# A fused decoder layer on eight cores: ternary weight passes of the gate and up matrices moved and reformed on ScalarE

### Which function is being tuned?

```python
def weight_quant(w):
    scale = jnp.clip(jnp.mean(jnp.abs(w)), EPS)
    return jnp.clip(jnp.round(w / scale), -1.0, 1.0) * scale
def h_bitlinear(x, w):
    return jnp.einsum('bsh,oh->bso', act_quant(fwht(x)), weight_quant(w))
# ffn(h): gate = h_bitlinear(h, w_gate); up = h_bitlinear(h, w_up)
#         h_bitlinear(silu(gate) * up, w_down)
x = x + self_attention(layernorm(x), wq, wk, wv, wo)
x = x + cross_attention(layernorm(x), ctx, seg, W_kvc, W_dq, W_uq, W_qr, W_uk, W_kr, W_uv, W_o)
x = x + ffn(layernorm(x))
```

### Which lines change?

The three gate sign passes that stood among the exponentials now stand behind them. Two gate magnitude passes, not one, stand ahead of the exponentials. The up matrix is rounded as the others are: one magnitude pass on ACT, a scaling on DVE, a sign pass on ACT; its quarters are loaded behind the last weighing. The banks of the maxima start one pair further. The warm-up has four more products.

```diff
-MAX_JOBS = [(4 * (n // 8) + 2 * (n % 2), n % 8 // 2, 2 + 2 * (n % 3)) for n in range(32)]
+MAX_JOBS = [(4 * (n // 8) + 2 * (n % 2), n % 8 // 2, 2 + 2 * ((n + 1) % 3)) for n in range(32)]
-SUMS_AT = [3, 7, 11]
-SIGNS_AT = [23, 26, 29]
+SUMS_AT = [6, 10]
@@ loads
             load("in_wqr0", (wqr0[:, :], wqr[0:P, :]))
-            load_ffn(1, (0, 1, 2))
             sp.wait_ge(sems["pv"], 4 * KC)
             sp.wait_ge(sems["den"], KC)
             load("in_wqr1", (wqr1[:, :], wqr[P:2 * P, :]))
-            load_ffn(1, (3,))
-            sp.wait_ge(sems["st_ps"], 2 * H)
             load("in_rope_x", (ropex_sb[:, :, :], rope_cross))
+            load_ffn(1)
             load_ffn(2)
@@ PE
-            warm_up(12, 7)
+            warm_up(16, 7)
-                if j == 10:
+                if j == 12:
                     sum_weights(0)
@@ ACT
-                elif n == 30:
-                    magnitudes(0, 0)
+                elif n in (24, 28):
+                    magnitudes(0, n // 4 - 6)
             for j in range(2 * H):
                 exponentials(j)
...
                 if j in SUMS_AT:
-                    magnitudes(0, 1 + SUMS_AT.index(j))
-                elif j in SIGNS_AT:
-                    rounded_signs(0, SIGNS_AT.index(j))
+                    magnitudes(0, 2 + SUMS_AT.index(j))
+            rounded_signs(0, 0)
             act.wait_ge(sems["st_ps"], 2 * H)
             act.wait_ge(sems["in_wqr0"], 16)
             act.copy(wqr_hi[0][:, :], wqr0[:, :]).then_inc(sems["wqr_hi"], 1)
+            rounded_signs(0, 1)
+            rounded_signs(0, 2)
+            act.wait_ge(sems["in_wqr1"], 16)
+            act.copy(wqr_hi[1][:, :], wqr1[:, :]).then_inc(sems["wqr_hi"], 1)
             rounded_signs(0, 3)
             act.wait_ge(sems["pv"], 4 * KC)
             act.wait_ge(sems["den"], KC)
-            signs_and_sums(1, 0)
-            act.wait_ge(sems["in_wqr1"], 16)
-            act.copy(wqr_hi[1][:, :], wqr1[:, :]).then_inc(sems["wqr_hi"], 1)
-            signs_and_sums(1, 1)
-            signs_and_sums(1, 2)
+            magnitudes(1, 0)
+            magnitudes(1, 1)
+            magnitudes(1, 2)
...
-                    signs_and_sums(1, 3)
+                    magnitudes(1, 3)
...
             for p in range(HP):
                 act.copy(vp_hi[:, p, :], vp[:, p, :]).then_inc(sems["vp_hi"], 1)
+                if p == 3:
+                    rounded_signs(1, 0)
+                    rounded_signs(1, 1)
             act.wait_ge(sems["den"], KC)
+            rounded_signs(1, 2)
+            cross_exp(0)
+            rounded_signs(1, 3)
             magnitudes(2, 0)
-            cross_exp(0)
+            cross_exp(1)
             magnitudes(2, 1)
-            cross_exp(1)
             magnitudes(2, 2)
             cross_evacuate(0)
@@ DVE
             for quarter in range(2):
-                ternary(1, quarter)
+                scaled(1, quarter)
             mask_and_centre(0)
             rotate_queries(1)
+            scaled(1, 2)
+            scaled(1, 3)
             denominators(0)
-            ternary(1, 2)
             mask_and_centre(1)
             denominators(1)
-            ternary(1, 3)
             cross_low(0)
```

More of the change, by code:

```diff
@@ L88 @@
 kv_ps kv kr_ps kr kd kT_ps kT vT_ps vT ak_ps ak ak_twice vo_ps vo
-signs magic wabs gate_threshold wtot_ps wtot scaled gated ternary downed
+magic wabs gate_threshold wtot_ps wtot scaled gated ternary downed
 smax_ps smax nms nmt_ps nmt st_ps probs low_sum high_sum pv den at wo_ps x1
@@ L904, in high_parts @@
                     act.copy(parts_of[j][:, odd, :], rot[:, 2 * odd, :]).then_inc(sems["rope_h"], 1)
[L906 to L918, removed]
             def magnitudes(n, quarter):
@@ L928, in rounded_signs @@
             def rounded_signs(n, quarter):
-                act.wait_ge(sems["scaled"], 2 * n + quarter + 1)
+                act.wait_ge(sems["scaled"], 4 * n + quarter + 1)
                 if quarter == 0:
@@ L936, in rounded_signs @@
                 act.activation(w, wst[:, cols], ACT.Sign, bias=unmagic[:, :], saturate=False
[L937 to L941, removed]
+                               ).then_inc(sems[("gated", "ternary", "downed")[n]], 1)
             def values(t):
@@ L1220, in thresholds @@
                     return
[L1221 to L1224, removed]
+                step(dve.reciprocal(wthr[:, n:n + 1], wsc[:, n:n + 1]))
                 settle()
[L1227 to L1232, removed]
             def scaled(n, quarter):
```

### Where does the old version spend its time?

One profiled execution on the slowest core, in us unless ns is written; L12 is line 12 of the kernel. 1 busy time (PEld: TensorE's weight loads), 2 busy tenths in 40 slices (PEclk: granted clock), 3 DMA queues, 4 the chain that ended last, 5 costly groups with the idle time before them and its releaser, 6 DMA issues.

```text
span 310.6 us, 5150 instructions; the slowest of 8 cores (303.5 to 310.6 us)
## 1 busy us (share of the span) xinstructions
PE 281.8 (91%) x2032; PEld 210.1 (68%) x2032; DVE 239.6 (77%) x360; ACT 164.8 (53%) x207; POOL 109.0 (35%) x101
## 2 busy tenths in 40 slices
PE   7899759999899899799999998898999999797986
PEld 6788648785432323234699998787789999695554
DVE  2699517989947698745666998998976779999993
ACT  2641301212488776998787232443757634657661
POOL 2338400001001054322645954424100666685500
PEclk9999969999979999999999999999999999999999
DMA  6999999969995010597000703300000000000002
GB/s 175 243 327 160 193 206 158 224 176 280 338 339 168 0 69 2 164 349 299 2 1 2 267 5 135 135 2 0 0 3 2 3 0 2 2 2 0 35 2 101
DMA packets 14168, 35.50 MB, mean 114 GB/s; under 512 B 1760, under 2 KB 2656, under 8 KB 12864
## 3 DMA queue, kind: packets, MB, share of 16 engines
q1 hardware_dynamic: 13488, 34.05, 40.0%
q0 software_dynamic: 656, 1.11, 1.2%
HBM read 29.07 MB, written 1.05 MB: 97 GB/s over the span
## 4 chain that ended last, share of the span: by engine, by line
PE 36%; DVE 15%; issue 4%; ACT 4%; POOL 3%; DVEq 0%; ACTq 0%
PE ps L700 7%; PE ps L571 4%; PE ps L602 3%; PE ps L712 3%; PE ps L587 2%; DVE f2s L1462 2%; PE ps L597 1%; PE ps L596 1%; PE ps L595 1%; POOL ex L1729 1%; PE ps L562 1%; PE ps L545 1%; PE ps L740 1%; PE ps L532 1%; PE ps L638 1%
## 5 line engine op out<-in xcount | busy, mean ns | idle before, releaser
L1263 DVE TENSOR_REDUCE negmax<-ps 128x2 f32<-128x1024 f32 x32 | 38.0, 1219 | 10.9 <-PE ps L514 9.6
L960 ACT ACTIVATE pt<-ps 128x1024 f32<-128x1024 f32 x32 | 30.9, 1023 | 8.4 <-PE ps L532 8.2
L514 PE MATMUL ps<-ks,qs 96*128 96x512 f32 x64 | 24.5, 468 | 5.6 <-issue 5.6
L532 PE MATMUL ps<-qs,ks 98*128 98x512 f32 x64 | 21.7, 445 | 3.9 <-ACT pt L960 2.2
L532 PEld LDWEIGHTS ps<-qs,ks 98*128 98x128 f32 x64 | 10.5, 194 | 21.2 <-ACT pt L960 15.0
L1692 POOL DMA_DIRECT2D qs<-rows x4 | 2.3, 588 | 58.6 <-ACT rows L951 58.6
L1007 ACT ACTIVATE sgate<-sg 128x512 f32<-128x512 f32 x16 | 10.1, 628 | 19.4 <-DVE sg L1412 19.3
L700 PE MATMUL ps<-fqT,up_w 128*128 128x128 bf16 x256 | 16.9, 219 | 3.0 <-DVE hid L1423 3.0
L712 PE MATMUL ps<-had_sb,hid 128*128 128x128 f32 x128 | 17.8, 282 | 1.1 <-ACT hx L1014 1.1
L1704 POOL TENSOR_SCALAR wst<-wst,wthr 128x2048 f32<-128x2048 f32 x4 | 9.8, 2466 | 23.9 <-DVE wthr L1219 14.2
L545 PE MATMUL ps<-pt,vw 128*32 128x512 f32 x128 | 17.9, 632 | 0.0
(11 more groups left out here) (202 smaller groups left out, 785.6 us busy)
## 6 DMA issues: line engine op xcount, KB each, us to landing
wox_sb<-in_wox SPq DMA_DIRECT2D x8, 512.0 KB, 13.0
wst<-in_gateT SPq DMA_DIRECT2D x4, 1024.0 KB, 14.0
wst<-in_upT SPq DMA_DIRECT2D x4, 1024.0 KB, 7.0
wst<-in_downT SPq DMA_DIRECT2D x4, 1024.0 KB, 5.3
qs<-parts SPq DMA_DIRECT2D x24, 128.0 KB, 12.8
wuqT_sb<-in_wuqT SPq DMA_DIRECT2D x2, 768.0 KB, 18.5
ks<-parts SPq DMA_DIRECT2D x12, 128.0 KB, 12.6
xcur<-in_x SPq DMA_DIRECT2D x4, 256.0 KB, 4.8
```

Of the source, the lines that this page charges most:

```text
L514: mm = pe.matmul(ps[:, b0 + u, :], qs[0:96, h + u, t * P:(t + 1) * P], ks[0:96, h // 2, :], start=True, stop=True)
L532: mm = pe.matmul(ps[:, b0 + u, :], ks[0:98, pair, kt * P:(kt + 1) * P], qs[0:98, 2 * pair + u, :], start=True, stop=True)
L960: act.activation(pt[j % 8][:, :], ps[:, b0:b0 + 2, :].rearrange("p b q -> p (b q)"), ACT.Exp, scale=SELF_SCALE).then_inc(sems["probs"], 1)
L1263: dve.tensor_reduce(negmax[:, t, h:h + 2], ps[:, b0:b0 + 2, :], AX.X, ALU.max, negate=True).then_inc(sems["smax"], 1)
```

### What were the times without the change?

| what | value |
|---|---|
| three timed runs, us | 310.17, 322.78, 336.04 |
| median, us | 322.78 |
| the profiled execution, us | 312.42 |
| its span on the slowest core, us | 310.6 |
| spans of the eight cores, us | 303.5 to 310.6 |
| PE, DVE, ACT, POOL busy, share of the span | 91%, 77%, 53%, 35% |
| share of the chain that ended last: PE, DVE, ACT, POOL | 36%, 15%, 4%, 3% |

### Did it help?

The kernel now needs 3.9% more time.

The changed kernel is slower: the ratio to the kernel before is 1.0394, with a 95% interval of 1.0345 to 1.0442. Its runs took 320.04 to 323.56 us (median 322.37); the kernel before, measured beside it, had a median of 311.71 and a lowest time of 309.17 us. The ratio compares fast executions alone, and two of the six of the kernel before, 322.78 and 336.04 us, were slow ones.

The account below looks back on a forecast made before the run. PE was taken to bound the kernel nearly everywhere. The terms -3 - 0.5 + 1.5 + 2 summed to 0 us, giving 310.5 us against the fastest run of 310.2, with a range of 304 to 320 us.

Parts of the forecast that it names:

- The late up loads cost 1.5 us: Behind the last weighing: up quarters issued there land late, their magnitude pass delays the copy of the transposes; 1.5 us lost.
- Taking the gate sign passes out of the exponentials gives 3 us: Slice from 124 us: moving three gate sign passes of 2.00 us behind the exponentials returns PE's idle time, about 3 us.
- The late first cross exponential costs 2 us: Cross attention: third up sign pass precedes the first cross exponential, so DVE's sums start 4.3 us later; 2 us lost.
- The bank order gives 0.5 us: Banks of the maxima: first score pair is freed one maximum earlier, at most 1.2 us, counted as 0.5 gained.
- The rival: Up loads in time, PE otherwise busy during late cross exponential: gain about 4 us, 303 us; over 2% faster, chance 0.24.

### Why was the prediction wrong?

It forecast no change, 310.5 us with a range up to 320, and the kernel took 322.4 us, 3.9% more. The main cause of the outcome is that the loads of the up matrix arrive after PE needs ACT. ACT's magnitude passes over them stand in its stream ahead of the copies of the transposes, and on the slowest core ACT stood waiting for DMA while PE waited for ACT for 4.80 us. On the median core the copy comes 4.1 us later for it and the stretch behind the copy is 1.5 us longer, together 5.6 of the 9.6 us that its span grew. With nothing but these passes moved behind the copies, on a second chip, PE's wait was 0.0 us on every profiled core at full clock (a mean granted clock of 0.95 and over), and the two stretches were 5.6 us shorter than in the measured result and 2.9 us shorter than in the changed kernel on that chip. Over all executions there the median core at full clock went from 317.6 to 308.9 us; in the profiled ones, what goes beyond the two stretches lies where the kernels are alike. Point by point:

- "The late up loads cost 1.5 us." This step failed. The mechanism was right and the term was mis-sized: 5.6 us. The forecast took a landing time of 7 us and 350 GB/s from a schedule in which the loads were spread over 14 us. All issued within 7 us, behind 1 MB of cross attention weights and tables, they took 12.8 us, at 212 GB/s from 136 to 144 us and 306 from 144 to 152 on the slowest core, and the first was issued at 136.6 us only. The third magnitude pass ended at 155.2 us there, not at 151. Why the rate stayed under 350 GB/s was not tried.
- The products that PE does after a wait were not in the sum at all. Behind its 4.80 us without work the granted clock was 0.62 from 152 to 160 us, and 32 products took 6.18 us instead of 3.57. In the kernel with the passes behind the copies it was 1.00 there. This is the 1.5 us of the median core.
- "Taking the gate sign passes out of the exponentials gives 3 us." This step failed as well, by more than the first. The slice that the 3 us were read from had at most 30% of 7.77 us idle, 2.3 us. From the first exponential to the last, ACT took as long as before (51.5 and 51.4 us), and PE started its projection 1.8 us later behind it, so PE took 55.2 us for this part instead of 53.5: a loss of 1.7 us. The change has another part there that the forecast left unpriced, the new places of the gate magnitude passes. Their price was measured at a clock of 0.90 only: with the sign passes back among the exponentials the stage took 55.2 us, with them behind it 52.9 to 53.4, and with the magnitude passes at their old places as well 48.1. So the sign passes gave some 2 us on ACT there, of which 0.5 to 1.0 us reached the start of PE's projection, and the new places cost 4.8 us; that they cost the like at full clock is inferred, not shown.
- "The late first cross exponential costs 2 us." Right in mechanism and nearly in size: the stretch with it grew by 3.4 us, and the next one gave back 1.0 us. With the scalings and the sign pass out of its way the stretch took 31.0 us instead of 33.1.
- "The bank order gives 0.5 us." The size was right where nothing else differs: at 0.90, with the gate magnitude passes at their old places, the time from the first copy of `vp` to the first exponential is 11.4 us with the new banks and 11.9 us with the old. In the changed kernel another thing took it back. On every core of the kernel before this time is 11.3 us, and in the changed kernel it was 10.9 to 14.1 us, 11.7 in the median, since the second gate magnitude pass now stands ahead of the exponentials too and waited 2.5 to 4.7 us for its load. Where that wait was 1.2 us or less, on three profiled cores of the second chip at full clock, it was 10.1 us.
- The rival, faster by 4 us "if the up loads land in time", named a condition that was not met, but meeting it alone is not enough: with the up passes out of the way at full clock, the profiled median core took 308.5 us against 305.4 before. With the up passes, the cross exponential and the gate magnitude passes all put right, the kernel took 320.08 us where the kernel before took 322.85, on a chip that granted most cores 0.90: there the rounded up matrix and the later sign passes together are no loss, and the places of the passes around them had made the change slow. On the four cores at full clock in each of those kernels' runs the medians are 303.3 and 304.8 us, too few to tell them apart.

### What carries over to other kernels?

A pass that waits for a DMA is as dangerous for where it stands as for what it costs: on an engine that works in order it holds up every copy behind it, so put it behind the copies that the matmul engine needs, and let it wait there. When a pass is moved later, price the loads that its end releases, with the landing time of loads issued in a bunch and not that of the old schedule. And add to every new wait of PE of some microseconds the products behind it at the lower clock. To judge an edit on such a chip, compare the stretch that it touches on cores of one clock, and not whole spans alone: here cores differed by more than 10 us before the first edited instruction.

### What did the runs show of the hardware?

- Cores of one execution ran at different granted clocks. In one run of the changed kernel the means of cores 0 to 3 were 0.90, 0.89, 0.98 and 0.97, and they took 325.9, 324.3, 308.2 and 318.7 us. At 0.90 the windows of the profiled cores show 0.81 from some 20 to some 180 us. The Trainium skill, "TensorE: Matmul & The Clock Gate", section "Seeing it yourself", describes a current limit of 13/16, 81.2%, that takes a whole die; the level agrees, but here it held for pairs of cores while the other pair of the die ran free, and the measurement decides.
- Which cost is the largest depends on that clock: moving the up passes out of the way of the copies gave back 2.9 to 5.6 us in the stretches up to and behind the copy on cores at 0.98 and 1.0 us on cores at 0.90, whose slower projection (17.04 us instead of 13.95) covers most of the late loads; the early exponential gave back 2.1 and 2.5 us.
- The same scaling on DVE took 1.28 us alone and 1.9 to 2.3 us while POOL worked on SBUF (4.12 us for two against 2.48). The Trainium skill, "SBUF — State Buffer", section "Who interferes with whom", says that such an instruction can hold the port pair shared with GpSimd as an exclusive lock; the trace agrees with a wait, though not which of the two held the lock.
